# Prologue of a cross attention without its identity products: query weights ahead of key weights, one context turn a key later

## The chip, the cores and the metric

The kernel runs on one Trainium2 chip, on all eight of its cores. They lie on two dies, cores 0 to 3 and cores 4 to 7. Every core runs the same program on its own inputs, and no core waits for another. A core has TensorE (PE in the profile, PEld for its weight loads), VectorE (DVE), ScalarE (ACT), GpSimd (POOL) and SyncE (SP), which here only issues DMAs. The engines run their own instruction streams and meet through semaphores. The metric is the device time of the slowest core, in microseconds.

## What is computed

Two layers, each of a cross attention, a self mixing and a mixture of experts, on 8 x 64 latent tokens of 256 features and a context of 8 x 1024 tokens. The change lies in the first of the six stages:

```python
x = x + _L0_xattn_ref(_layernorm(x), ctx_1024, cos, sin, ...)

def _L0_xattn_ref(latents, context, cos, sin, ...):
    lat = layer_norm(latents, ln_lat_g, ln_lat_b)
    ctx = layer_norm(context, ln_ctx_g, ln_ctx_b)
    q = (lat @ Wq)                       # 16 heads of 64
    k, v = jnp.split(ctx @ Wkv, 2, axis=-1)
    k = apply_rope(k, cos, sin)
    attn = softmax(clip(q @ k.T * 64 ** -0.5, -11.0, 11.0))
    return (attn @ v) @ Wo + bo
```

Five further stages follow (windowed self attention, experts, cross attention, a decaying convolution with a feed-forward part, experts), and none of them is edited.

## The kernel before

Each core works through the whole first cross attention for all eight batches, and from the second stage on only through its own eighth of the latent tokens. In `cross_attention_0` a *unit* is one batch and one half of the heads: 16 units (`UNITS`), each of eight keys (`ST`). A *pair* is two heads, 128 columns. `("key", n)` stands for one 128 x 512 piece of the projected keys: one pair, one half of the context. It goes through all five engines:

- TensorE, `project_key`: six products of 128 x 512 (L213 to L215, in three parts because context and weights are each split into a high and a low part, `zT_hi`/`zT_lo` and `wk_hi`/`wk_lo`) into one of two PSUM banks. It waits for `key_read` of the key before last, and the first key of a half waits for `zT_ready`.
- ScalarE, `swap_key` (L523, L524): two copies with the halves exchanged into `ksin`, once GpSimd is done with the key before last.
- VectorE, `key_products` (L631, L633): `kcos` and `ksin` with bias and the rope factors. The first of the two counts `key_read`.
- GpSimd, `add_key` (L455): their sum into `keys`.

The other parts of the prologue are `("q", n)`, the query products of one pair (L805; two products, four rows of the trace, then a ScalarE copy L554), `("turn", (half, k))`, four TensorE transposes of the normalised context (L798), followed by ScalarE's `zT_hi` (L516) and VectorE's `zT_lo` (L666), which counts `zT_ready`, `("kbias", half)`, 16 small products with the key weights (L779), and `stats` and `norm` of the next batch's context on VectorE. A tuple written out by hand, `START`, gives the order of these parts, and TensorE, ScalarE, VectorE and GpSimd each walk through it and do their share:

```python
START = (("q", 0), ("q", 1), ("turn", (0, 0)), ("kbias", 0), ("q", 2), ("turn", (0, 1)), ("q", 3), ("key", 0), ("turn", (1, 0)), ("key", 1),
         ("turn", (1, 1)), ("key", 2), ("q", 4), ("key", 3), ("kbias", 1), ("key", 4), ("stats", 0), ("q", 5), ("key", 5), ("stats", 1),
         ("q", 6), ("key", 6), ("q", 7), ("key", 7), ("norm", 0), ("vbias", 0), ("key", 8), ("norm", 1), ("key", 9))
```

Ahead of START, in this order on each engine:

- SyncE issues, one behind the other on one queue, the loads of the small columns, `x`, the two halves of the first context (into `raw`, called room in the profile), the key weights `wk` and the query weights `wq` (L377, L378; both lie in the tile keys, 1 MB each), the rope factors, `wv`, `wo` and smaller ones. Later it reloads `raw` with the context of batch 1, as soon as GpSimd has split it and TensorE has done all four turns.
- GpSimd makes the identity `ident`, then takes roots for the norms and computes `z_lo` (L461), the low part of the context.
- VectorE takes the statistics of `x` and normalises it into `lat` (called mix in the profile, L714), takes those of the context, normalises its first half (L614), splits the first half of the key weights (L699, after `wk_rounded` 1), normalises the second half, splits the second.
- ScalarE computes the filter's small columns, copies the turned latents into `latT` (L492, called mix too), rounds the key weights into `wk_hi` (L496, after `wk_loaded`), rounds the two halves of the context into `z_hi` (L509), and then begins START with the copies of query 0 and 1.
- TensorE runs `keep_clock` with 36 products of the identity with itself, waits for `lat`, turns it (L786, eight transposes), runs six more identity products, waits for `latT` and `wq`, and begins START.

The helper is

```python
def keep_clock(nc, bank, ident, n):
    for _ in range(n):
        nc.tensor.matmul(bank[:, 0:P], ident[:], ident[:], start=True, stop=True)
```

Its results are overwritten by the first real product of that bank. Later stages call it too, and those calls stay. Behind START, TensorE's loop over the units does in each step one score (L828), one key two steps ahead, and one weighing of the values (L213 to L215 again, on `p_hi`, `p_lo`, `z_hi`, `z_lo`).

Of the kernel before, what the change touches and what calls it, by code (L numbers as in the profile page):

```python
# [17 lines left out]
P = 128  # L18
# [64 lines left out]
def program(nc, A):  # L83
    ctx = ExitStack()
    with ctx:
# [40 lines left out]
        with ExitStack() as own:  # L126
            cross_attention_0(own, nc, A, sb, sem, c)
# [31 lines left out]
# [4 lines that stand above are left out]
# [99 lines left out]
def cross_attention_0(own, nc, A, sb, sem, c):  # L262


    x, ident, ps = c.x, c.ident, c.ps
# [15 lines left out]
    q = sb("q", [P, NPAIR, B, N], own)  # L281
# [4 lines left out]
    wq, wk = (keys[1][:].rearrange("p a s -> p (a s)")[:, i * KT * H * DH:(i + 1) * KT * H * DH].rearrange("p (k n) -> p k n", k=KT)  # L286
              for i in range(2))
    kbias = sb("kbias", [P, NPAIR], own)
# [30 lines left out]
    mix_ps = [ps[:, 4, :], ps[:, 5, :]]  # L319
# [8 lines left out]
    wq_loaded = sem("wq_loaded"); wk_loaded = sem("wk_loaded"); wvo_loaded = sem("wvo_loaded")  # L328
# [15 lines left out]
    def halves(hf):  # L344
        return slice(hf * (ST // 2), (hf + 1) * (ST // 2))
# [13 lines left out]
    def key_ahead(u, t):  # L359
# [4 lines left out]


    START = (("q", 0), ("q", 1), ("turn", (0, 0)), ("kbias", 0), ("q", 2), ("turn", (0, 1)), ("q", 3), ("key", 0), ("turn", (1, 0)), ("key", 1),
             ("turn", (1, 1)), ("key", 2), ("q", 4), ("key", 3), ("kbias", 1), ("key", 4), ("stats", 0), ("q", 5), ("key", 5), ("stats", 1),
             ("q", 6), ("key", 6), ("q", 7), ("key", 7), ("norm", 0), ("vbias", 0), ("key", 8), ("norm", 1), ("key", 9))

    with nc.Block() as block:  # L370
        @block.sync
        def _(sp):
            sp.dma_start(c.cols[:], A["cols"]).then_inc(cols_loaded, 16)
            sp.dma_start(x[:], A["x"].rearrange("(t two) n d -> (two n) t d", two=2)).then_inc(x_loaded, 16)
            for hf in range(2):
                sp.dma_start(raw[:, halves(hf)], ctx_d[0][:, halves(hf)]).then_inc(first_loaded[hf], 16)
            sp.dma_start(wk, A["wk_pairs"].rearrange("(k p) n -> p k n", p=P)).then_inc(wk_loaded, 16)  # L377
            sp.dma_start(wq, A["wq_pairs"].rearrange("(k p) n -> p k n", p=P)).then_inc(wq_loaded, 16)  # L378
            sp.dma_start(cosT[:], A["cosT"]).then_inc(rope_loaded, 16)
            sp.dma_start(sinT[:], A["sinT"]).then_inc(rope_loaded, 16)  # L380
            sp.dma_start(wv[:], A["wv"].rearrange("(k p) n -> p k n", p=P)).then_inc(wvo_loaded, 16)
            sp.dma_start(wo[:], A["L0_xattn_Wo"].rearrange("(k p) n -> p k n", p=P)).then_inc(wvo_loaded, 16)
            sp.dma_start(bo[:], A["rows"][:, ROW_AT["L0_xattn_bo"]:ROW_AT["L0_xattn_bo"] + D].to_broadcast([P, D])).then_inc(bo_loaded, 16)
            for dst, name in ((c.fold, "fold"), (c.causal, "causal")):
                sp.dma_start(dst[:], A[name]).then_inc(c.sa_loaded, 16)
            sp.dma_start(c.sa_wgate[:], A["L0_attn_Wgate"].rearrange("(k p) n -> p k n", p=P)).then_inc(c.sa_loaded, 16)

            def spread_denominators(u):

                sp.wait_ge(mix_copied, KT * (u + 1))  # L390
                if u >= 4:
                    sp.wait_ge(out_mm, u // 4)
                pairs = slice((u % 2) * HALF, (u % 2 + 1) * HALF)
                sp.dma_start(den_rows[u:u + 1], mix[0:1, 0, 8 * (u % 2):8 * (u % 2) + 8, (u // 2) % 2, :]).then_inc(den_stored, 16)
                sp.wait_ge(den_stored, 16 * (u + 1))
                sp.dma_start(den_few[:], den_rows[u].rearrange("h n -> (h n)").rearrange("(p m) -> p m", p=P)).then_inc(den_gathered, 16)
                sp.wait_ge(few_ready, u + 1)
                sp.dma_start(rden_rows[u].rearrange("h n -> (h n)").rearrange("(p m) -> p m", p=P), rden_few[:]).then_inc(rden_stored, 16)
                sp.wait_ge(rden_stored, 16 * (u + 1))
                heads = rden_rows[u:u + 1].rearrange("o (j a) n -> o a j n", a=2)  # L400
                for a in range(2):
                    sp.dma_start(rden[64 * a:64 * a + 64, pairs, (u // 2) % 2, :],
                                 heads[:, a].to_broadcast([64, HALF, N])).then_inc(den_spread, 16)

            for b in range(1, B):

                sp.wait_ge(z_split, 2 * b)
                sp.wait_ge(z_turned, 2 * KT * b)
                sp.dma_start(raw, ctx_d[b]).then_inc(ctx_loaded, 16)
                if b >= 2:  # L410
                    spread_denominators(2 * b - 4)
                    spread_denominators(2 * b - 3)

            sp.wait_ge(z_split, 2 * B)
            sp.wait_ge(z_turned, 2 * KT * B)
            sp.dma_start(c.pick, A["pick"]).then_inc(c.sa_loaded, 16)
            sp.dma_start(c.sa_wqk, A["L0_attn_Wqk"].rearrange("(k p) n -> p k n", p=P)).then_inc(c.sa_loaded, 16)
            sp.dma_start(c.sa_wproj, A["L0_attn_Wproj"].rearrange("(k p) n -> p k n", p=P)).then_inc(c.sa_loaded, 16)
            for u in range(UNITS - 4, UNITS - 1):
                spread_denominators(u)  # L420
# [347 lines left out]
        @block.tensor  # L768
        def _(pe):
            pe.wait_ge(consts_made, 1)  # L770
            keep_clock(nc, mix_ps[0], ident, 36)

            def offset_products(w, half):

                for pair in range(HALF * half, HALF * (half + 1)):
                    for k in range(KT):
                        for a in range(2):
                            at = pair * P + 64 * a
                            last = nc.tensor.matmul(tail_ps[64 * a:64 * a + 64, pair:pair + 1], w[:, k, at:at + 64], c.col("L0_xattn_ln_ctx_b", k),  # L779
                                                    start=k == 0, stop=k == KT - 1)  # L780
                return last

            pe.wait_ge(lat_ready, 1)
            for k in range(KT):
                for t in range(TT):
                    last = nc.tensor.transpose(keys_ps[k][:, t * P:(t + 1) * P], lat[:, t, k * P:(k + 1) * P], ident[:])  # L786
                last.then_inc(lat_turned, 1)
            keep_clock(nc, mix_ps[0], ident, 6)
            pe.wait_ge(latT_ready, KT)
            pe.wait_ge(wq_loaded, 16)  # L790

# [114 lines left out]
            for u in range(UNITS):  # L906
                for t in range(ST):

                    n = u * ST + t
# [1227 lines left out]
```

## Time and profile before

| | us |
|---|---|
| median of three runs | 804.42 |
| the three runs | 802.37, 804.42, 862.64 |
| the profiled execution, its own time | 803.41 |
| its span on the slowest core (core 4) | 801.7 |
| spans of the eight cores | 779.1 to 801.7 |
| busy on core 4: PE, DVE, ACT, POOL | 767.9, 551.1, 411.2, 225.4 |

The span runs from the first to the last instruction of a core; the execution's own time has 1.7 us more around it. The profile is of one execution, and its numbers are compared with each other and not with the median. The granted clock is the share of TensorE's full 2.4 GHz that the chip let through; it is given for stretches of time. Starts are counted from the start of the span of the core in question. A matmul of 32-bit numbers stands as two rows in the trace, and products overlap, so the duration of one is longer than its distance to the next.

### The profile page before, as it was taken

Reading aid. Unit: us, or ns where it says so; the run is one execution under the profiler, and the core shown is the slowest. Engines: PE = TensorE matmul, PEld = TensorE weight load, DVE = VectorE, ACT = ScalarE, POOL = GpSimd, SP = SyncE. Lnnn points to the kernel's source line nnn. Section 1 sums busy time; section 2 is a strip of 40 time slices with the busy share of each in tenths; the row PEclk is TensorE's granted clock in tenths of the full one; section 3 lists DMA queues with packets and bytes.
Section 4 is the critical chain, followed back from the end, with each engine's and each line's share of the span. In section 5 each row is a group of like instructions: output and inputs, shape, how many; then the busy total and the mean of one; then the engine's idle time right before and its main releaser. Section 6 shows DMA issues by size and latency. Waiting matters only on the chain. (4 is left out here: it accounts for less than half of the span.)

```text
span 801.7 us, 12141 instructions; the slowest of 8 cores (779.1 to 801.7 us)
## 1 busy us (share of the span) xinstructions
PE 767.9 (96%) x4398; PEld 612.5 (76%) x4398; DVE 551.1 (69%) x1091; ACT 411.2 (51%) x729; POOL 225.4 (28%) x237
## 2 busy tenths in 40 slices
PE   7899999999999999999999999999988989978897
PEld 7567888888888888888888888888766456656844
DVE  5569778869978988996997996766465534323432
ACT  3556555665755676675676665665411513220231
POOL 2344234334324434432443432342024100000000
PEclk9788888889999999999999999999999999999999
DMA  8410010010011001001002001000049996993920
GB/s 250 123 38 1 1 54 7 2 60 7 2 22 39 8 8 53 8 8 54 8 1 60 8 1 59 3 8 7 8 109 305 317 301 221 314 295 105 303 77 4
DMA packets 56203, 65.29 MB, mean 81 GB/s; under 512 B 14968, under 2 KB 48200, under 8 KB 56016
## 3 DMA queue, kind: packets, MB, share of 16 engines
q1 hardware_dynamic: 56144, 64.52, 26.4%
q8 instruction: 35, 0.57, 0.3%
q14 instruction: 24, 0.20, 0.1%
HBM read 64.38 MB, written 0.13 MB: 80 GB/s over the span
## 5 line engine op out<-in xcount | busy, mean ns | idle before, releaser
L455 POOL TENSOR_TENSOR keys<-kcos,ksin 128x512 f32<-128x512 f32 x128 | 167.8, 1311 | 322.0 <-DVE ksin L633 322.0
L532 ACT ACTIVATE p_hi<-clipped 128x512 fp32r<-128x512 f32 x128 | 81.1, 633 | 182.6 <-DVE clipped L642 182.6
L828 PEld LDWEIGHTS ps<-qblk,keys 128*128 128x128 f32 x1024 | 138.1, 198 | 15.2 <-POOL keys L455 2.3
L828 PE MATMUL ps<-qblk,keys 128*128 128x128 f32 x1024 | 141.2, 283 | 1.4 <-POOL keys L455 1.4
L642 DVE TENSOR_SCALAR clipped<-ps 128x512 f32<-128x512 f32 x128 | 87.6, 685 | 60.6 <-PE ps L828 59.8
L213 PE MATMUL ps<-zT_hi,wk_hi 128*128 128x512 f32 x256 | 117.0, 457 | 0.8 <-DVE kcos L631 0.7
L213 PE MATMUL ps<-p_hi,z_hi 128*128 128x512 f32 x256 | 104.8, 410 | 1.0 <-ACT mix L546 0.9
L631 DVE SCALAR_TENSOR_TENSOR kcos<-ps,kbias,cosT 128x512 f32<-128x512 f32 x128 | 94.8, 741 | 14.1 <-ACT ksin L524 14.0
L214 PE MATMUL ps<-p_lo,z_hi 128*128 128x512 f32 x256 | 103.6, 405 | 0.0
L215 PE MATMUL ps<-p_hi,z_lo 128*128 128x512 f32 x256 | 103.5, 404 | 0.0
L215 PE MATMUL ps<-zT_hi,wk_lo 128*128 128x512 f32 x256 | 103.3, 404 | 0.0
L214 PE MATMUL ps<-zT_lo,wk_hi 128*128 128x512 f32 x256 | 103.3, 404 | 0.0
L650 DVE TENSOR_TENSOR p_lo<-ps,p_hi 128x512 fp32r<-128x512 f32 x128 | 87.3, 682 | 13.5 <-ACT ps L533 13.5
L633 DVE SCALAR_TENSOR_TENSOR ksin<-ksin,kbias_swap,sinT 128x512 f32<-128x512 f32 x128 | 95.3, 744 | 0.0
L523 ACT COPY ksin<-ps 64x512 f32<-64x512 f32 x128 | 74.7, 583 | 9.3 <-PE ps L215 5.7
L533 ACT ACTIVATE ps<-clipped 128x512 f32<-128x512 f32 x128 | 74.8, 585 | 0.0
L524 ACT COPY ksin<-ps 64x512 f32<-64x512 f32 x128 | 74.0, 578 | 1.5
L213 PEld LDWEIGHTS ps<-p_hi,z_hi 128*128 128x128 f32 x256 | 49.7, 194 | 14.7 <-DVE p_lo L650 2.4
L215 PEld LDWEIGHTS ps<-p_hi,z_lo 128*128 128x128 f32 x256 | 49.7, 194 | 11.8
L215 PEld LDWEIGHTS ps<-zT_hi,wk_lo 128*128 128x128 f32 x256 | 50.3, 196 | 10.9
L213 PEld LDWEIGHTS ps<-zT_hi,wk_hi 128*128 128x128 f32 x256 | 50.9, 199 | 8.8 <-issue 1.7
L214 PEld LDWEIGHTS ps<-p_lo,z_hi 128*128 128x128 f32 x256 | 49.6, 194 | 10.4
(335 smaller groups left out, 963.3 us busy)
## 6 DMA issues: line engine op xcount, KB each, us to landing
room<-in_ctx SPq DMA_DIRECT2D x11, 1024.0 KB, 5.8
x_rawT<-in_ctx_T SPq DMA_DIRECT2D x8, 1024.0 KB, 11.4
up_a<-in_L_ffn_w SPq DMA_DIRECT2D x8, 512.0 KB, 11.1
down_a<-in_L_ffn_w SPq DMA_DIRECT2D x8, 512.0 KB, 13.1
x_raw<-in_ctx SPq DMA_DIRECT2D x4, 1024.0 KB, 11.9
up_a<-in_L_ffn_W SPq DMA_DIRECT2D x3, 1024.0 KB, 13.2
down_a<-in_L_ffn_W SPq DMA_DIRECT2D x3, 1024.0 KB, 12.5
up_c<-in_L_ffn_W SPq DMA_DIRECT2D x3, 1024.0 KB, 17.1
```

The lines of the kernel that those rows point to most:

```text
L213: nc.tensor.matmul(out, w[0], m[0], start=start, stop=False)
L214: nc.tensor.matmul(out, w[0], m[1], start=False, stop=False)
L215: return nc.tensor.matmul(out, w[1], m[0], start=False, stop=stop)
L455: nc.gpsimd.tensor_tensor(out=keys[u % 2][:, t % HALF, (t // HALF) * HS:(t // HALF + 1) * HS], in0=kcos[t % 2][:], in1=ksin[t % 2][:], op= ...
L523: nc.scalar.copy(ksin[t % 2][0:64], keys_ps[t % 2][64:128])
L532: nc.scalar.activation(p_hi[n % NH][:], clipped[n % 2][:], ACT.Exp, scale=DH ** -0.5)
L533: nc.scalar.activation(score_ps[t % 2], clipped[n % 2][:], ACT.Exp, scale=DH ** -0.5).then_inc(exp_done, 1)
L631: nc.vector.scalar_tensor_tensor(out=kcos[t % 2][:], in0=keys_ps[t % 2], scalar=kbias[:, pair:pair + 1], in1=cosT[:, at], op0=ALU.add, op1 ...
L633: nc.vector.scalar_tensor_tensor(out=ksin[t % 2][:], in0=ksin[t % 2][:], scalar=kbias_swap[:, pair:pair + 1], in1=sinT[:, at], op0=ALU.add ...
L642: nc.vector.tensor_scalar(clipped[n % 2][:], score_ps[t % 2], top, -top, ALU.min, ALU.max).then_inc(clip_done, 1)
L650: nc.vector.tensor_tensor(out=p_lo[n % NH][:], in0=score_ps[t % 2], in1=p_hi[n % NH][:].bitcast(F32), op=ALU.subtract).then_inc(p_split, 1)
L828: last = nc.tensor.matmul(score_ps[t % 2][:, j * P:(j + 1) * P], keys[u % 2][:, j, t * P:(t + 1) * P], qblk[u % 2][:, j].rearrange("p a n ...
```

## The change

The 36 and the 6 identity products ahead of and behind the turn of the latents are gone. SyncE issues the load of the query weights before that of the key weights. In START, the last turn of the first batch's context, `("turn", (1, 1))`, stands behind key 2 instead of ahead of it, on all engines that walk through START.

```diff
-             ("turn", (1, 1)), ("key", 2), ("q", 4), ("key", 3), ("kbias", 1), ("key", 4), ("stats", 0), ("q", 5), ("key", 5), ("stats", 1),
+             ("key", 2), ("turn", (1, 1)), ("q", 4), ("key", 3), ("kbias", 1), ("key", 4), ("stats", 0), ("q", 5), ("key", 5), ("stats", 1),
...
+            sp.dma_start(wq, A["wq_pairs"].rearrange("(k p) n -> p k n", p=P)).then_inc(wq_loaded, 16)
             sp.dma_start(wk, A["wk_pairs"].rearrange("(k p) n -> p k n", p=P)).then_inc(wk_loaded, 16)
-            sp.dma_start(wq, A["wq_pairs"].rearrange("(k p) n -> p k n", p=P)).then_inc(wq_loaded, 16)
...
             pe.wait_ge(consts_made, 1)
-            keep_clock(nc, mix_ps[0], ident, 36)
-
             def offset_products(w, half):
...
                 last.then_inc(lat_turned, 1)
-            keep_clock(nc, mix_ps[0], ident, 6)
             pe.wait_ge(latT_ready, KT)
             pe.wait_ge(wq_loaded, 16)
```

TensorE, from its first instruction to query 2, before (ident is the identity, mix the latents and their transpose, keys the two weight tiles, room the context):

```order
L768 UNCONDITIONAL_BRANCH
L162 MATMUL ps<-ident 128x128 x36
L786 MATMUL ps<-ident,mix 128x128 x8
L162 MATMUL ps<-ident 128x128 x6
L805 MATMUL ps<-mix,keys 128x512 x4
L798 MATMUL ps<-ident,room 128x128 x4
L779 MATMUL ps<-cols,keys 64x1 x16
L805 MATMUL ps<-mix,keys 128x512 x2
```

and after, where the lines below L770 are numbered two or three lower:

```order
L768 UNCONDITIONAL_BRANCH
L784 MATMUL ps<-ident,mix 128x128 x8
L802 MATMUL ps<-mix,keys 128x512 x4
L795 MATMUL ps<-ident,room 128x128 x4
L777 MATMUL ps<-cols,keys 64x1 x16
L802 MATMUL ps<-mix,keys 128x512 x2
```

Nothing stands any more ahead of the turn of the latents, or between it and the queries; the order of the real work is the same.

ScalarE, from the copies of key 1 to those of key 3, as a piece of the difference:

```order
 L523 COPY ksin<-ps 64x512
 L524 COPY ksin<-ps 64x512
-L516 CAST zT_hi<-ps 128x512
-L523 COPY ksin<-ps 64x512
-L524 COPY ksin<-ps 64x512
+L523 COPY ksin<-ps 64x512
+L524 COPY ksin<-ps 64x512
+L516 CAST zT_hi<-ps 128x512
 L554 COPY q<-ps 128x512
 L523 COPY ksin<-ps 64x512
```

The first two rows are those of key 1; the fourth `zT_hi` has moved behind the two copies of key 2, and TensorE's turn and VectorE's `zT_lo` move in the same way. On SyncE the two loads exchange places:

```order
-L377 DMA keys<-in_wk_pairs 128x2x1024
-L378 DMA keys<-in_wq_pairs 128x2x1024
+L377 DMA keys<-in_wq_pairs 128x2x1024
+L378 DMA keys<-in_wk_pairs 128x2x1024
 L379 DMA cosT<-in_cosT 128x1024
 L380 DMA sinT<-in_sinT 128x1024
```

All that comes behind them on the queue stays as it was.

## Rows read from the trace of the kernel before

**Rows 1.** The cores: span and mean granted TensorE clock of each.

```profile
core 3: 783.1 us, clock 0.999
core 4: 801.7 us, clock 0.958
core 5: 798.7 us, clock 0.958
```

**Rows 2.** The page, core 4: busy time; granted clock in 40 slices, in tenths.

```profile
PE 767.9 (96%) x4398; PEld 612.5 (76%) x4398; DVE 551.1 (69%) x1091; ACT 411.2 (51%) x729; POOL 225.4 (28%) x237
...
PEclk9788888889999999999999999999999999999999
```

**Rows 3.** Stretches of core 4: busy time by engine, then clock, DMA share, GB/s.

```profile
2.00:4.00 2.00, 1.94 (x9) 1.94 (x10) 0.64 (x4) 0.77 (x1) 0.22 (x4) 1.00 0.65 150
22.00:24.00 2.00, 2.00 (x35) 1.60 (x35) 2.00 (x3) 0.00 (x0) 1.30 (x1) 0.89 0.90 256
```

**Rows 4.** Timelines around 60 us: first score product of core 4, then of core 5.

```profile
61.41 1.36 PE L828 MATMUL ps<-qblk,keys 128*128 128x128 f32 x8 [0.21 <-POOL keys L455]
...
59.30 1.36 PE L828 MATMUL ps<-qblk,keys 128*128 128x128 f32 x8 [0.20 <-POOL keys L455]
```

**Rows 5.** Timeline of TensorE, core 4: start, duration, instruction, [idle before <-releaser].

```profile
2.06 11.05 PE L162 MATMUL ps<-ident 128*128 128x128 f32 x72 [2.06 <-POOLq L430]
14.30 1.09 PE L786 MATMUL ps<-ident,mix 128*128 128x128 f32 x8 [1.20 <-DVE mix L714]
...
17.96 3.67 PE L805 MATMUL ps<-mix,keys 128*128 128x512 f32 x8 [1.23 <-DMA keys<-in_wq_pairs]
...
23.05 2.39 PE L805 MATMUL ps<-mix,keys 128*128 128x512 f32 x4
27.50 0.72 PE L798 MATMUL ps<-ident,room 128*128 128x128 f32 x4 [2.06 <-DVE zT_lo L666]
28.05 3.45 PE L805 MATMUL ps<-mix,keys 128*128 128x512 f32 x4
...
31.72 0.44 PE L214 MATMUL ps<-zT_lo,wk_hi 128*128 128x512 f32 x1
```

**Rows 6.** Timeline of core 4, ScalarE and VectorE, 15 to 24 us.

```profile
15.00 1.45 ACT L492 ACTIVATE mix<-ps,cols 128x512 f32<-128x512 f32 x2 [8.29 <-PE ps L786]
...
16.34 2.18 ACT L496 ACTIVATE wk_hi<-keys,cols 128x1024 fp32r<-128x1024 f32 x2
...
19.61 1.04 ACT L509 CAST z_hi<-room 128x1020 fp32r<-128x1020 f32 x1 [1.09 <-DVE room L614]
...
20.69 3.41 DVE L614 TENSOR_SCALAR room<-room,ctx_mv,ctx_rstd 128x256 f32<-128x256 f32 x4
```

**Rows 7.** DMA issues of core 4: KB each, us from issue to landing.

```profile
keys<-in_wk_pairs SPq DMA_DIRECT2D x1, 1024.0 KB, 11.8
keys<-in_wq_pairs SPq DMA_DIRECT2D x1, 1024.0 KB, 14.5
```

**Rows 8.** Timeline of TensorE, core 0: the first eight rows of query products.

```profile
17.77 5.37 PE L805 MATMUL ps<-mix,keys 128*128 128x512 f32 x8 [2.07 <-DMA keys<-in_wq_pairs]
```

**Rows 9.** A stretch of core 0, columns as in rows 3.

```profile
20.00:22.00 2.00, 2.00 (x4) 0.90 (x3) 2.00 (x2) 0.00 (x0) 2.00 (x1) 0.50 1.03 350
```

**Rows 10.** Timeline of TensorE, core 5: second context turn, and a product of key 0.

```profile
26.71 0.72 PE L798 MATMUL ps<-ident,room 128*128 128x128 f32 x4 [1.14 <-DVE zT_lo L666]
...
29.63 0.43 PE L214 MATMUL ps<-zT_lo,wk_hi 128*128 128x512 f32 x1
```

**Rows 11.** Timeline of core 4, 34 to 39 us.

```profile
34.55 0.75 DVE L631 SCALAR_TENSOR_TENSOR kcos<-ps,kbias,cosT 128x512 f32<-128x512 f32 x1 [4.99 <-ACT ksin L524]
...
36.04 1.30 POOL L455 TENSOR_TENSOR keys<-kcos,ksin 128x512 f32<-128x512 f32 x1 [8.45 <-DVE ksin L633]
...
36.71 0.72 PE L798 MATMUL ps<-ident,room 128*128 128x128 f32 x4 [1.39 <-DVE zT_lo L666]
...
38.84 2.27 PE L805 MATMUL ps<-mix,keys 128*128 128x512 f32 x4
```

## The prediction

> **What bounds the kernel now.** I read the cores first, since the time is that of the slowest one. Core 4 ends at 801.7 us, core 5 at 798.7, core 3 at 783.1; the mean granted clock is 0.958 on cores 4 and 5 and 0.999 on core 3 [rows 1]. The page's row of forty slices of 20 us says when on core 4: tenths of 7 or 8 from the second slice to the ninth, 9 after it, so from some 20 to 180 us [rows 2]; the stretch of 22 to 24 us, at 0.89, holds the fall itself [rows 3]. The page has TensorE at 96% busy [rows 2]. So the kernel is TensorE-bound behind a prologue of some 37 us, and a microsecond saved ahead of that should arrive at the end. Two cores of one die, at one clock, show it: the first score product starts at 61.41 us on core 4 and at 59.30 on core 5 [rows 4], 2.1 us apart, and the spans are 3.0 apart: what was lost by then was not made up. The sum is therefore made of delays on core 4's TensorE before 62 us.
>
> In the prologue I followed TensorE row by row [rows 5]. The 36 identity products (72 rows of the trace, two a product) run from 2.06 to 13.11 us, while the engine has nothing else. The eight turns of the latents start at 14.30, the six identity products follow, and the first query product starts at 17.96, after 1.23 us of waiting for the query weights. Query 2 ends at 25.44; then TensorE waits 2.06 us for the first zT_lo and goes on at 27.50.
>
> **The change, part by part.** *The 42 identity products.* All of them lie in time that TensorE would spend waiting (for lat, then for wq), so taking them off saves nothing by itself. What they may have done is keep the clock up. Nothing ran before them on TensorE, and at first they are slow: nine rows over 2 to 4 us [rows 3] (the column of the granted clock reads 1.00 there), where 72 in 11.05 us make 13 in 2 us on the mean. Without them the turns of the latents begin after 14 us of nothing, so I count them at half the clock: 1.09 us from 14.30 becomes some 2. ScalarE's two latT copies (1.45 us from 15.00, [rows 6]) then end near 17.1 instead of 16.45, the second one waiting for the last four turns.
>
> *The query weights ahead.* The wait that ends at 17.96 shows the landing of the query weights, 14.5 us after their issue; the key weights, issued just ahead, took 11.8 [rows 7], so they were there some 3 us earlier, near 14.7. The loads are equal in size and issued back to back, so I let them exchange landings. The queries then wait for latT and start at 17.1, 0.9 earlier than 17.96. Their eight rows take 3.67 us at the full clock. Core 0 shows the other case: six identity products, 2.07 us of idling, then the same eight rows in 5.37 us [rows 8] with the granted clock at 0.50 over 20 to 22 us [rows 9]; that is 1.2 GHz, half of 2.4. Wholly at half speed they would take 6.9 (twice the 3.45 of four rows at 28.05, [rows 5]). I take 5.4, the nearest row, because that core too began after idling. The end of the queries moves by +0.9 us; the bounds are -0.9 (full clock) and +2.4 (half throughout). Behind them stand one turn, the first key offsets and query 2, and then the 2.06 us wait. So the cost is 0. If query 2 is at half speed too (3.45 for 2.39), the bound becomes 3.5 late, less 2.06: 1.4 on the path.
>
> The wait that ends at 27.50 belongs to the other engines. VectorE's second half of the norm takes 3.41 us from 20.69, with GpSimd at work beside it [rows 6]; then come ScalarE's rounding and its copies, and VectorE's zT_lo, which releases the turn. The key weights, later now, hold ScalarE's wk_hi, which started at 16.34: it starts at 17.9, and its two pieces (2.18 us) end at 20.1, where the rounding of the context stood ready at 19.61. That rounding and the GpSimd work behind it come 0.5 us later. VectorE needs the first half of wk_hi, there at 19.0, only after its first half of the norm, and it gets more of the second half done before GpSimd starts; I leave 0.1 us of the 0.5, bounds 0 and 0.5. Core 5, whose zT_lo came 0.8 earlier (its turn starts at 26.71, [rows 10]), loses more by a landing at the same time, up to 0.8, but it has 3.0 us in hand.
>
> *The clock after the wait.* On core 4 the granted clock falls again: the turn at 27.50 and four rows of query 3 lead to a product at 31.72, 4.22 us later [rows 5]. On core 5 the same way takes 29.63 less 26.71, 2.92 us [rows 10], after an idle of only 1.14. So 1.3 us on core 4 is lost to half speed after an idle of 2.06. With query 2 ending 0.9 later, the idle shrinks to about 1.2, near core 5's; I take the 1.3 as gained, with 0 as the other bound, since core 0's fall came after 2.07 of idling.
>
> *The turn one key later.* After key 1 TensorE waits 1.39 us for the third zT_lo, turns at 36.71 and only then does key 2 [rows 11]. Key 2 needs just that VectorE has read key 0: kcos, 34.55 + 0.75 = 35.30. It now fills the wait. The turn comes at about 36.95, and query 4 at 37.4 instead of 38.84. That is 1.4 us. Next late could be key 4, which needs the fourth zT_lo: ScalarE's swap of key 2 waits for GpSimd's key 0 (36.04 + 1.30 = 37.34), ends at 38.6, VectorE's two products end at 40.0, zT_lo at 40.7. TensorE comes to key 4 at about 42.3, so 1.6 us of cover remain. The reload of the context, which waits for that turn on SyncE's queue, is issued some 0.3 us later; VectorE reads it only after key 4 in the order of START, so I count nothing for it. Bounds: -1.6 (the wait and the tail of the product ahead of it) and 0.
>
> Sum for core 4: 801.7 + 0 + 0.1 - 1.3 - 1.4 = 799.1; core 5 by the same way is 798.7 + 0.8 - 1.4 = 798.1, so core 4 stays the slowest. The profiled execution took 803.41 for its span of 801.7, and the median is 1.0 above that: 801.8.
>
> The page "TensorE: Matmul & The Clock Gate" of the Trainium skill (Why this matters for your kernels) speaks against the change: it would have the engine warmed by matmuls ahead of the work that counts. By that rule the 42 products are worth the difference of the two clocks on the queries, 1.7 us between the two rows named above, and by the trace those 1.7 us end in a wait; the sum would be the same.
>
> **The rivals.** *A: the die keeps its clock.* Cores 4 and 5 were at full clock when the queries began, and some 5 us on it fell to 0.81. On the other die core 0 stood at 0.50 just then, and that die never fell (core 3: 0.999). If cores of a die that set in together at full speed bring the fall about, the changed kernel, in which every core begins its queries at half clock, may be spared it. Then the slowest core is like core 3: 783.1 less its own gain in the turn, taken as 1.4, plus 1.7 and 1.0: 784. Against it: it is one execution, and the later start may only move the fall.
> The same page of the Trainium skill (Part 1) has a peak-current limit that takes a die to 13/16 once three of its cores run dense matmuls, while the load lasts. Core 4's 0.81 agrees; that core 3 stays at 0.999 under the same load, and that core 4 is at 9 tenths or more after the ninth slice, does not. By the rule alone, A would not happen.
> *B: the turn's gain is eaten* by the chain swap, kcos, ksin, GpSimd add, which already takes turns with TensorE around 40 us: then 803.2. Against it stand the 1.6 us of cover.
> *C, slower: half clock outlasts its cover.* If the clock is still low when query 2 ends, that is if it ends after 27.5, TensorE is 1.4 late, key 0 runs at half speed too (six products 0.26 apart become 0.52, +1.6), and the 1.3 is not gained: 801.7 + 0.1 + 3.0 - 1.4 = 803.4, or 806.1 with the 2.7 on top. For it speaks that the turns are short and TensorE does little before 17 us; against it core 0, whose eight rows took less than 6.9 us, so that its clock was back before they ended.
> *D: a longer or double fall of the clock*, as one of the three runs of before, 862.64, may have had. No row prices it; nothing ties it to the change.
>
> **How the numbers follow.** Forecast 0.47, A 0.23, B 0.14, C 0.10, D 0.06. The forecast's own range is 801 to 805, from its bounds: 0.3 less with the longer gap and no delay of the context, 3.1 more without both gains and with the 0.5. The range must reach to A, since leaving it out would leave out 0.29: 781 to 807, with some room under 784 for cores as early as core 0. Two per cent (about what a measurement of this kernel can tell from no change) is 16 us, so only A is faster by that and only D slower: 0.23, 0.71, 0.06.
>
> **What the profile after would show.** TensorE's first product near 14.3 and at half pace; the first query product near 17 and waiting for ScalarE, not for a DMA; query 2 ending near 26.4 with about 1 us of waiting behind it; no product of 0.8 us around 28 to 31; no wait between key 1 and key 2; query 4 near 36.2 on core 4 (38.84 less 2.7, plus 0.1). The prediction is wrong if the first zT_lo comes over 1 us later, if key 4 waits for the fourth zT_lo, or if the granted clock of the die differs.

## The result, and the profile after

The changed kernel takes 785.56 us (median of four executions, 784.45 to 785.71), the kernel before 803.52 in the same measurement: a ratio of 0.9773, 95% interval 0.9749 to 0.9797. That is 18 us, in a change that touches the first 40 us of the program. The ratios here leave out executions in which the clock of one die stood clearly below that of the other; since that clock is what this study turns on, the text below counts it, execution by execution.

The cores come first, as in [rows 1] (span and mean granted TensorE clock of each, changed kernel):

```profile
core 3: 776.6 us, clock 0.996
core 4: 781.0 us, clock 0.995
core 5: 776.6 us, clock 0.999
...
core 7: 784.0 us, clock 0.995
```

Core 4 went from 801.7 to 781.0 us, and its mean clock from 0.958 to 0.995. The page's slices of the slowest core, now core 7, show the same:

```profile
PE 739.4 (94%) x4314; PEld 584.4 (75%) x4314; DVE 549.9 (70%) x1091; ACT 411.3 (52%) x729; POOL 225.1 (29%) x237
...
PE   2999999999999999999999999999989899979897
...
PEclk9999999999999999999999999999999999999999
```

No slice is under 9 tenths; in [rows 2] eight were. TensorE's busy time on the slowest core fell by 28.5 us, from 767.9 to 739.4, although the 84 rows taken out made up only 12.6 us of it (11.05 in [rows 5], and 1.50 for the six products). So most of the time did not come out of the prologue; it is the clock of the 160 us behind it. The kernel before shows the same by itself: its cores 4 to 7, at a mean clock of 0.958 or 0.959, spanned 797.1 to 801.7 us, and its cores 0 to 3, at 0.993 to 0.999, 779.1 to 783.1. In the changed kernel all eight lie between 776.6 and 784.0. The end of the fall on core 4 before (stretches as in [rows 3]):

```profile
180.00:182.00 2.00, 2.00 (x13) 1.82 (x13) 0.90 (x2) 0.18 (x1) 0.26 (x1) 0.81 0.00 0
...
183.00:184.00 1.00, 1.00 (x6) 0.82 (x5) 1.00 (x4) 0.99 (x2) 0.81 (x1) 1.00 0.00 0
```

The prologue itself, core 4, TensorE (answers to [rows 5]):

```profile
14.41 1.94 PE L784 MATMUL ps<-ident,mix 128*128 128x128 f32 x8 [14.41 <-DVE mix L714]
...
17.22 6.42 PE L802 MATMUL ps<-mix,keys 128*128 128x512 f32 x8 [0.87 <-ACT mix L492]
...
25.03 1.98 PE L802 MATMUL ps<-mix,keys 128*128 128x512 f32 x4
...
27.51 0.63 PE L795 MATMUL ps<-ident,room 128*128 128x128 f32 x4 [0.50 <-DVE zT_lo L666]
27.97 1.88 PE L802 MATMUL ps<-mix,keys 128*128 128x512 f32 x4
```

The turn of the latents takes 1.94 us instead of 1.09 and the eight query rows 6.42 instead of 3.67. These durations are what shows the half clock (four rows wholly at half speed took 3.45 in [rows 5]); the column of the granted clock reads 1.00 for this core from 16 to 24 us. The wait that ended the queries' row before, for the query weights, is now one for ScalarE. All of the delay ends in the wait for zT_lo, which has shrunk from 2.06 to 0.50 us: the second context turn starts at 27.51, before at 27.50. ScalarE and VectorE of core 4 (answers to [rows 6]):

```profile
17.92 2.19 ACT L496 ACTIVATE wk_hi<-keys,cols 128x1024 fp32r<-128x1024 f32 x2 [0.75 <-DMA keys<-in_wk_pairs]
...
20.01 1.02 ACT L509 CAST z_hi<-room 128x1020 fp32r<-128x1020 f32 x1
20.70 3.40 DVE L614 TENSOR_SCALAR room<-room,ctx_mv,ctx_rstd 128x256 f32<-128x256 f32 x4
```

wk_hi now waits for the key weights, starts 1.6 us later and holds back the rounding by 0.4; VectorE's norm starts and ends where it did. The loads did exchange their landings, within 0.6 us (core 4; 11.8 and 14.5 in [rows 7]):

```profile
keys<-in_wq_pairs SPq DMA_DIRECT2D x1, 1024.0 KB, 12.4
keys<-in_wk_pairs SPq DMA_DIRECT2D x1, 1024.0 KB, 14.4
```

And the turn one key later, core 4 (answers to [rows 11]):

```profile
33.56 0.50 PE L213 MATMUL ps<-zT_hi,wk_hi 128*128 128x512 f32 x1 [0.49 <-DVE kcos L631]
...
35.06 0.60 PE L795 MATMUL ps<-ident,room 128*128 128x128 f32 x4
35.50 1.88 PE L802 MATMUL ps<-mix,keys 128*128 128x512 f32 x4
```

Key 2 starts after 0.49 us of waiting for kcos, where a wait of 1.39 stood, and the turn behind it starts at once. Query 4 is at 35.50 instead of 38.84. The first score of cores 4 and 5 (answers to [rows 4]) comes 5.8 and 4.3 us earlier. That is more than the 2.7 us that the prediction counted for core 4, and the clock is in it: before, both cores ran at 0.81 from 23 us on.

```profile
55.65 1.16 PE L825 MATMUL ps<-qblk,keys 128*128 128x128 f32 x8 [0.49 <-POOL keys L455]
...
55.05 1.16 PE L825 MATMUL ps<-qblk,keys 128*128 128x128 f32 x8 [0.48 <-POOL keys L455]
```

### The profile page after: what moved, and what is told of

Its sections match the earlier page's. It is cut to its first block and busy times, and to the rows that moved or that the text cites. A ratio compares the mean times of both kernels' runs of the same rounds, so it can differ in the third digit from the quotient of the medians.

```text
span 784.0 us, 11974 instructions; the slowest of 8 cores (776.6 to 784.0 us)
## 1 busy us (share of the span) xinstructions
PE 739.4 (94%) x4314; PEld 584.4 (75%) x4314; DVE 549.9 (70%) x1091; ACT 411.3 (52%) x729; POOL 225.1 (29%) x237
## 5 line engine op out<-in xcount | busy, mean ns | idle before, releaser
L825 PEld LDWEIGHTS ps<-qblk,keys 128*128 128x128 f32 x1024 | 132.9, 191 | 15.6 <-POOL keys L455 2.5
L825 PE MATMUL ps<-qblk,keys 128*128 128x128 f32 x1024 | 136.1, 276 | 1.6 <-POOL keys L455 1.6
L213 PE MATMUL ps<-zT_hi,wk_hi 128*128 128x512 f32 x256 | 112.5, 439 | 2.0 <-DVE kcos L631 1.8
L213 PE MATMUL ps<-p_hi,z_hi 128*128 128x512 f32 x256 | 103.0, 402 | 1.6 <-ACT mix L546 1.2
L214 PE MATMUL ps<-p_lo,z_hi 128*128 128x512 f32 x256 | 101.8, 398 | 0.0
L215 PE MATMUL ps<-p_hi,z_lo 128*128 128x512 f32 x256 | 101.6, 397 | 0.0
L215 PE MATMUL ps<-zT_hi,wk_lo 128*128 128x512 f32 x256 | 100.4, 392 | 0.0
L214 PE MATMUL ps<-zT_lo,wk_hi 128*128 128x512 f32 x256 | 100.3, 392 | 0.0
L215 PEld LDWEIGHTS ps<-p_hi,z_lo 128*128 128x128 f32 x256 | 48.2, 188 | 11.8
L213 PEld LDWEIGHTS ps<-zT_hi,wk_hi 128*128 128x128 f32 x256 | 48.5, 190 | 10.5 <-DVE kcos L631 3.2
L215 PEld LDWEIGHTS ps<-zT_hi,wk_lo 128*128 128x128 f32 x256 | 48.0, 188 | 10.7
```

The source lines that it names most:

```text
L213: nc.tensor.matmul(out, w[0], m[0], start=start, stop=False)
L214: nc.tensor.matmul(out, w[0], m[1], start=False, stop=False)
L215: return nc.tensor.matmul(out, w[1], m[0], start=False, stop=stop)
L825: last = nc.tensor.matmul(score_ps[t % 2][:, j * P:(j + 1) * P], keys[u % 2][:, j, t * P:(t + 1) * P], qblk[u % 2][:, j].rearrange("p a n ...
```

## The experiments

Each execution lists span and mean granted clock of every core. Cores 0 and 1, 2 and 3, 4 and 5, 6 and 7 move together in them, so I count a *pair* of cores as fallen when one of its cores is under 0.985. An *undisturbed* core is one at 0.985 or more, and the mean span of those cores measures an edit apart from the clock. The limit has a price. From a mean of 0.996, a fall to 0.81 pulls a core under 0.985 only if it lasts some 45 us (an estimate: 0.011 of 781 us, by the 0.19 that is lost), so shorter falls aren't counted, and long half clock can count as one. *Fallen* below means this mean, and *fall* a stretch at 0.81 in a profile. The runs were made in four sets, each on a chip of its own; "before" is the kernel before on the same chip in the same set.

| run | set | executions | with a fallen pair | fallen pairs | median us | before: median us, executions with a fallen pair |
|---|---|---|---|---|---|---|
| e1 no 36 | 1 | 6 | 5 | 8 of 24 | 803.50 | 804.71, 19 of 19 |
| e2 no 6 | 1 | 10 | 8 | 14 of 40 | 804.43 | same |
| e3 loads only | 1 | 12 | 12 | 25 of 48 | 806.58 | same |
| e4 turn only | 1 | 5 | 5 | 14 of 20 | 808.07 | same |
| e5 no 42 | 2 | 11 | 0 | 0 of 44 | 787.27 | 787.70, 6 of 35 |
| e6 changed kernel | 2 | 13 | 2 | 4 of 52 | 786.00 | same |
| e7 changed + 36 | 2 | 10 | 1 | 1 of 40 | 786.66 | same |
| e8 no 42, turn | 2 | 12 | 2 | 4 of 48 | 786.91 | same |
| e9 changed kernel | 3 | 6 | 0 | 0 of 24 | 784.98 | 803.32, 10 of 11 |
| e10 no 42 | 3 | 6 | 0 | 0 of 24 | 786.47 | same |
| e11 changed + 36 | 4 | 6 | 5 | 15 of 24 | 802.31 | 804.63, 17 of 17 |
| e12 no keep_clock at all | 4 | 12 | not counted | all means under 0.985 | 803.79 | same |

The theory named 1 in the expectations was rival A of the prediction: the fall comes when cores set in together with the queries at full clock.

**e1**, the products ahead of the turn away:

```diff
-            keep_clock(nc, mix_ps[0], ident, 36)
```

> The kernel before without the 36 identity products ahead of the latents' turn; the six behind it, the load order and START are as before. Theory 1 (the fall of a die's clock to 0.81 comes when its cores set in together with the query products at full clock): the turn and the six products are then the first work and end near 16, at half clock; the queries begin about 2 us later, still at half clock, so no die falls and the time is 784 to 788. Theory 2 (the fall comes from anything else in the program or the chip, and the 36 products have no part in it): 801 to 804, as before. Theory 3 (the load order or the turn did it): the same 801 to 804.

Five of six executions had a fallen pair, one was at 787.65. Fewer pairs fell than in the kernel before (8 of 24 against 53 of 76), and still the median is the old one. The six products do more than expected: TensorE is at full clock when the queries start, 3.60 to 3.83 us for the eight rows on five of eight cores. In the same profiled execution no pair fell. So cores that set in at full clock don't bring the fall about every time. The kernel before said so already: on its die that never fell, cores 1 and 3 took the eight rows in 3.67 us, at full clock.

**e2**, the products behind the turn away:

```diff
-            keep_clock(nc, mix_ps[0], ident, 6)
             pe.wait_ge(latT_ready, KT)
```

> The kernel before without the six identity products behind the latents' turn; the 36 ahead of it stay. Theory 1: between the turn's end near 15.2 and the queries at 17.9 TensorE idles 2.7 us instead of 1.2 to 2.1; if the clock has gone down by then on most cores, no die falls: 784 to 788; if it is still up on three or four cores of a die, that die falls: 801 to 804, and the products' rows tell which (3.7 us for the first eight query rows at full clock, 5.4 or more with half clock). Theory 2: 801 to 804 whatever the rows say.

By its own test theory 1 fails here. On all eight cores of the profiled execution the eight query rows take 5.7 to 6.5 us, and yet pairs fall in eight of ten executions. Stretches of core 4 (busy time of PE, PEld, DVE, ACT, POOL, then clock, DMA share, GB/s) show when:

```profile
18.00:20.00 2.00, 2.00 (x3) 0.93 (x4) 2.00 (x4) 1.04 (x1) 0.20 (x1) 0.50 0.96 336
...
39.00:40.00 1.00, 1.00 (x14) 0.59 (x12) 0.35 (x1) 0.20 (x2) 0.57 (x1) 1.00 0.97 336
40.00:41.00 1.00, 1.00 (x31) 0.98 (x28) 0.00 (x0) 0.99 (x2) 0.72 (x1) 0.85 0.06 19
...
199.00:200.00 1.00, 1.00 (x6) 0.87 (x5) 0.96 (x3) 0.03 (x1) 0.00 (x0) 0.81 0.00 0
200.00:201.00 1.00, 1.00 (x5) 0.80 (x5) 1.00 (x2) 1.00 (x2) 0.00 (x0) 0.99 0.00 0
```

Half clock during the queries, full clock at 39 us, the fall within 40 to 41, the end at 200: some 160 us, as from 23 to 182.5 in the kernel before, only later. The later start is not tied to the half clock: in e3, with all 42 products and the queries at full clock on core 5, cores 4 and 5 fall from 40 to 200 as well.

**e3**, the loads exchanged, all products kept:

```diff
-            sp.dma_start(wk, ...)
             sp.dma_start(wq, ...)
+            sp.dma_start(wk, ...)
```

> The kernel before with only the two loads exchanged: query weights ahead of key weights, all 42 identity products kept. Theory 1: the queries follow the six identity products at once, at full clock, on all cores, also on those that idled 2 us in the kernel before; so the fall comes at least as often, perhaps on both dies: 802 or more, up to 862 as in one run of before. Theory 3 (the load order keeps the die from falling): 784 to 787.

All twelve executions had a fallen pair, so the load order doesn't keep the clock up. It is also slower by itself: ratio 1.0041 (1.0022 to 1.006), and undisturbed cores have 783.0 us (48 of them) against 781.2. TensorE of core 3 in this run, which kept its clock from the 0.81, shows why:

```profile
15.75 3.63 PE L805 MATMUL ps<-mix,keys 128*128 128x512 f32 x8
...
20.77 1.98 PE L805 MATMUL ps<-mix,keys 128*128 128x512 f32 x4
...
26.88 0.79 PE L798 MATMUL ps<-ident,room 128*128 128x128 f32 x4 [4.12 <-DVE zT_lo L666]
27.45 3.46 PE L805 MATMUL ps<-mix,keys 128*128 128x512 f32 x4
```

The queries start two microseconds earlier, at full clock, and all of it is spent in the wait for zT_lo, 4.12 us here. Behind this wait query 3 takes 3.46 us, the time of half clock, where the changed kernel's took 1.88. One of the 25 fallen pairs is of the other kind: core 2 of the profiled execution has a mean of 0.981 and no stretch at 0.81, but three of 4 us at 0.50, from 604 to 616 us.

**e4**, the turn behind key 2, nothing else:

```diff
-             ("turn", (1, 1)), ("key", 2), ("q", 4), ...
+             ("key", 2), ("turn", (1, 1)), ("q", 4), ...
```

> The kernel before with only the fourth context turn moved behind key 2. Theory 1 and 2: the fall stays, and the move saves the wait behind key 1, 1.4 us of 803.5: about 802. If the turn's move kept the die from falling: 785 to 787. If its gain is eaten further on: 803.5.

The falls stay, in all five executions. The expected 802 did not come; the median of 808.07 is not read as a cost of the turn: five executions, each with two to four fallen pairs, leave the ratio unclear. The twelve undisturbed cores have 780.1 us against 781.2. The profile shows the fall by pairs. Core 2 first, then core 6 and core 7 of the same execution, over 22 to 24 us:

```profile
20.00:22.00 2.00, 2.00 (x8) 0.94 (x7) 2.00 (x1) 0.00 (x0) 2.00 (x1) 1.00 1.01 335
22.00:24.00 2.00, 2.00 (x37) 1.62 (x36) 2.00 (x4) 1.09 (x2) 0.08 (x1) 0.85 1.01 281
24.00:26.00 2.00, 1.85 (x4) 0.45 (x2) 0.63 (x2) 1.90 (x7) 1.97 (x1) 0.81 0.87 221
```

```profile
22.00:24.00 2.00, 2.00 (x38) 1.67 (x37) 2.00 (x3) 0.00 (x0) 1.47 (x1) 1.00 0.93 229
```

```profile
22.00:24.00 2.00, 2.00 (x22) 1.11 (x20) 2.00 (x4) 1.02 (x2) 0.15 (x1) 1.00 0.92 310
```

Cores 2 to 5, two on either die, fell within the same 2 us; 0, 1, 6 and 7 did the same work and didn't.

**e5 to e8** ran on a chip on which the kernel before itself stood at 787.7 us. e5 is both deletions and nothing more, e6 the changed kernel, e7 the changed kernel with the call of 36 put back, e8:

```diff
-            keep_clock(nc, mix_ps[0], ident, 36)
...
-            keep_clock(nc, mix_ps[0], ident, 6)
...
-             ("turn", (1, 1)), ("key", 2), ("q", 4), ...
+             ("key", 2), ("turn", (1, 1)), ("q", 4), ...
```

> The kernel before without any of the 42 identity products; loads and turn as before. Theory 1b, as the first four runs left it (each part of the identity products adds to the chance that a pair of cores falls to 0.81: 51 of 76 pairs fell with all 42, 8 of 24 with 6, 14 of 40 with 36): without them no pair or nearly none falls, 784 to 788, and undisturbed cores have the mean span of the kernel before, 781.2. If the load order or the turn is needed as well for a quiet clock, some pairs still fall: median over 797.

> The changed kernel once more, for a count: 0 of its 16 pairs fell in four executions. Theory 1b: few or none fall here too, 784 to 786. If that was luck, at a chance of a third per pair as in the kernels with some of the products, several pairs fall and the median is over 797.

> The changed kernel with the 36 identity products put back ahead of the latents' turn. Theory 1b: a third or more of the pairs fall, 800 to 805, though the load order and the turn are the new ones. If the load order or the turn were the cause of the quiet clock: 784 to 787.

> The kernel before without the 42 products and with the turn one key later; the key weights still load first. Theory 1b: no fall, and on undisturbed cores the turn's 1.4 us: a mean span near 780, as in the changed kernel (780.0), median 784 to 786. If the load order is a loss of its own (the run with the loads alone had undisturbed cores at 783.0 against 781.2), this is 1 to 2 us faster than the changed kernel; if it is a gain of 0.9 at the start of the queries, that much slower.

(The 51 of 76 pairs in the first of them is a miscount; it is 53.) The ratios to the kernel before are 1.0003 (0.9992 to 1.0013), 0.999 (0.997 to 1.001), 0.9999 (0.9985 to 1.0013) and 0.9987 (0.997 to 1.0003). So the 2.3% is not a property of the change alone: on this chip the whole change is worth 0.1%, if that. Each chip was used in one set only, so nothing tells the chip from the moment; "chip" below stands for both. It also means that e7 can't answer what it was asked. But the chip's calm makes the small terms readable, as mean spans of undisturbed cores: before 781.5 (253 cores), without the 42 products 781.9 (88), with the turn as well 780.65 (88), with the loads as well 780.7 (96), and that with 36 products again 781.65 (79). The turn's place saves 1.2 us, and the load order does nothing once the products are gone. The products' own price is not settled: taking all 42 out of the kernel before costs 0.4 us, putting 36 back into the changed one costs 1.0.

The profiles of this set show something that the means hide: falls to 0.81 with no identity product ahead of them. In e5 and e8 cores 6 and 7 have one of some 15 us, from 643 to 659 us. In e6, the changed kernel, cores 0 and 1 fell in the prologue, with the eight query rows at 6.59 us on core 0, so mostly at half clock, and cores 2 and 3 fell near 750 us and stayed down to the end of their work. Core 0:

```profile
22.00:24.00 2.00, 2.00 (x6) 0.82 (x5) 2.00 (x3) 0.00 (x0) 1.52 (x1) 0.90 0.94 283
24.00:26.00 2.00, 2.00 (x38) 1.78 (x37) 1.52 (x3) 1.64 (x3) 0.52 (x1) 0.81 1.04 331
...
50.00:51.00 1.00, 1.00 (x4) 0.70 (x4) 1.00 (x4) 0.18 (x1) 1.00 (x1) 0.85 0.00 0
51.00:52.00 1.00, 1.00 (x5) 0.45 (x3) 0.89 (x10) 0.98 (x2) 0.15 (x1) 1.00 0.00 0
```

It starts where the fall of the kernel before started, at 23 us, and ends after 28 us instead of 160. Its mean clock is 0.991, and none of these pairs counts as fallen. So the 42 products are not needed for a fall at 23 us.

**e9 and e10** repeat the changed kernel and e5, and met a chip of the first kind.

> The changed kernel a third time, in the hope of a chip on which the kernel before shows pairs of cores at 0.81 for 160 us in nearly every execution, as in the first measurement and in the first four experiments, and not of the kind of the second four, where it stood at 787.7 without them. If the chip is of the first kind: by theory 1b few pairs fall here, 784 to 787 against some 803; if the change has no part in the quiet clock, 801 to 804 too. If the chip is of the second kind: a ratio of 0.998 to 1.000, from the turn.

> The kernel before without the 42 identity products, loads and turn as before, a second time. On a chip of the first kind theory 1b has it at 785 to 789 like the changed kernel; if the products only share in the cause, between 787 and 804 with part of the executions slow, as the run without the 36 had it. On a chip of the second kind: a ratio of 1.000, as in the run e5.

Here the kernel before had a fallen pair in ten of eleven executions. Neither of the two others had one in six; with the four executions of the first measurement that makes ten for the changed kernel. Taking out the 42 products is enough: 786.47 against 803.32 us on the same chip. The profiles of e9, e10 and the first measurement, each without the products, show no fall on any core, short or long. The other two edits are worth 1.7 us on undisturbed cores (781.7 to 780.0, 48 cores each), near the 1.2 of the other chip.

**e11 and e12** met a third chip of the first kind. e11 is e7 again; e12 is the changed kernel without the 15 other calls of `keep_clock`, all in the later stages:

```diff
-            keep_clock(nc, ps[:, 7, :], ident, 8)
...
-            keep_clock(nc, ps[:, 7, :], ident, 16)
...
-            keep_clock(nc, ps[:, 7, :], ident, 18)
...
```

> The changed kernel with the 36 identity products put back, a second time. On a chip of the first kind (before near 803): if the 36 products by themselves bring falls of the clock, as they seemed to in the run without the six (14 of 40 pairs), a good part of the executions is near 803; if the load order or the turn, beside the missing six, is enough for a quiet clock, all are at 785 to 787. On a chip of the second kind (before near 787.7): 786 to 787, as in the run e7, and nothing is told apart.

> The changed kernel without any identity product, also without the 15 calls that stand in the later stages and around their starts. If those calls do there what they were written for, the later stages lose by half clock after their waits: some 2 to 10 us slower than the changed kernel on undisturbed cores (mean 780.0). If they are as idle as the 42, the same 780; if they bring late falls of the clock (two pairs fell near 700 us in the profiles of e2 and e3), those are gone.

e11 answers what e7 left: with the 36 products back, five of six executions have fallen pairs, with the load order and the turn of the changed kernel in place. The comparison is with ten executions of the changed kernel in two other measurements, none of them with a fallen pair; on this chip it wasn't run. Its profile has a late one too. Core 7, stretches:

```profile
578.00:582.00 4.00, 3.54 (x37) 1.89 (x36) 2.25 (x7) 1.59 (x3) 2.76 (x16) 0.99 0.83 221
582.00:584.00 2.00, 2.00 (x19) 1.72 (x15) 1.48 (x3) 0.00 (x0) 1.45 (x8) 0.81 0.97 298
...
742.00:744.00 2.00, 1.86 (x17) 1.67 (x15) 1.82 (x10) 0.00 (x0) 0.00 (x0) 1.00 0.89 275
```

It starts at 582 us, in the self attention behind the first cross attention, and lasts 160 us again.

e12 missed its expectation upwards: 803.79 us median, 799.80 at best, no core of its twelve executions at the 780.0 it was measured by. Its profiled execution has spans of 788.4 to 798.0. Core 0, the stage before last:

```profile
720.00:730.00 10.00, 3.83 (x11) 1.32 (x9) 6.09 (x15) 0.35 (x1) 1.08 (x2) 0.74 0.29 90
730.00:740.00 10.00, 2.27 (x8) 1.48 (x9) 6.13 (x24) 2.20 (x5) 0.54 (x1) 0.50 0.97 287
740.00:750.00 10.00, 7.73 (x46) 6.96 (x45) 1.19 (x4) 2.64 (x9) 0.53 (x1) 0.90 1.04 363
```

In the changed kernel the granted clock of core 0 is 1.00 in all of 710 to 740 us. The profiled execution of e12 has no fall to 0.81. Six of the other eleven may have one: in them both cores of a pair have means under 0.945, where the pairs of the other six are at 0.956 to 0.968, and they take 804.93 to 809.65 us and, one, 879.54. No trace of them was kept, so what they are stays open. They too lack the 42 products. Against the six others, 799.8 to 802.64 us, the helper's other calls can be priced. So the helper that costs 18 us in the prologue, on chips of the first kind, earns some 15 in the later stages (799.8 at best against the 785 of the changed kernel in two other measurements; it wasn't run on this one). That what follows a wait there has no other wait behind it would explain the difference; it is not shown.

By its medians the changed kernel is the fastest of all on each chip on which it ran.

## Why the prediction missed its likeliest case

**The time.** 785.56 us lies in the range 781 to 807, but not in the forecast's own 801 to 805, and 801.8 is 16 us off. What came is the time of rival A, put at 784 and at 0.23, and it came with another mechanism than A's; that the range holds it was luck in that sense. One of the prediction's own signs of being wrong came too: the granted clock of the die differs. The step that failed is the one at the end of "What bounds the kernel now": having found that the 0.81 of core 4 lies between some 20 and 180 us (23 and 182.5 in finer stretches), I made the sum "of delays on core 4's TensorE before 62 us" and took those 160 us over unchanged. They were the largest term, about 20 us (core 4 went from 801.7 to 781.0), and the edit acted on them.

**Rival A** had the right edit and the wrong reason. On chips of the first kind none of the 16 executions that lack the products and keep the later calls (10 of the changed kernel, 6 of e10) had a fallen pair, and of the 22 with 36 or 6 of them (e1, e2, e11) 18 had. But it isn't that cores set in together at full clock: in e2 they set in at half clock, and cores 4 and 5 fell at 40 us, in e1 most set in at full clock and in the profiled execution none fell, and in e6 cores 0 and 1 set in at half clock without any product and fell at 23 us, if only for 28. So the products make long falls frequent on these chips; they aren't the only thing that brings a fall. What ties identity products at 2 to 13 us to a fall at 23, 40 or 582 us is open. In the first set fewer products went with fewer fallen pairs (53 of 76 with 42, 14 of 40 with 36, 8 of 24 with 6), but the kernel before alone ranges from 19 of 44 in the third set to 53 of 76, and e11 has 15 of 24 with 36; what is clear is only some against none, 0 of 64. That e10 and the kernel before ran on one chip (0 of 24 against 19 of 44) is the strongest of it.

**The rules of the Trainium skill.** The "TensorE: Matmul & The Clock Gate" page of the Trainium skill (Why this matters for your kernels) would warm the engine ahead of the work that counts; the prediction had that the gain would end in a wait, and the rows agree (6.42 us for 3.67, and the wait 0.50 for 2.06). In the later stages, by e12, the rule holds: there the calls are worth some 15 us. The peak-current limit of its Part 1 takes a whole die while the load lasts. Of that, the 0.81 agrees; in e4 a pair fell beside a pair of its die that didn't, and the falls that a profile shows whole last 15, 28 or 160 us under a load that goes on. Three executions (882.87, 883.34 and 891.62 us) have a whole die at means of 0.81 to 0.83, near what a 0.81 held for the whole program would give; no trace of them was kept.

**The 42 products at nothing on the path:** by e5 their absence loses 0.4 us (781.5 to 781.9), by e10 0.2 (781.6 to 781.7), and by e6 and e7 36 of them cost 1.0. So nothing, to within 1 us. The prediction was right in this, for the cores that kept their clock.

**The start of the queries:** forecast at 17.1, came at 17.22, waiting for ScalarE. The eight rows took 6.42 us on core 4, forecast 5.4 with 6.9 as the bound. Over the eight cores of the profiled execution they took 5.15 to 6.42, so the value was the low end, and the cover of 2.06 was used up but for 0.50.

**The key weights behind:** wk_hi forecast at 17.9, came at 17.92; the rounding 20.1 against 20.01. I left 0.1 us of the delay; VectorE's zT_lo shows nothing of it.

**The clock after the wait:** no product of 0.8 us stands at 28 to 31 us any more, as forecast, but the die's clock changed as well, and the 1.3 us can't be read apart.

**The turn one key later:** forecast 1.4 us, measured 1.2 (781.86 to 780.65, e5 to e8). Not in the forecast is the 0.49 us for which key 2 now waits for kcos: at the full clock key 1 ends sooner, and VectorE's reading of key 0 comes last. Whether it is what is missing isn't shown. Query 4 came at 35.50 us, forecast near 36.2. Key 4 did not wait for the fourth zT_lo: on core 4 that ends at 38.87 us and key 4 starts at 39.72, so rival B is out. Query 2 ended at 27.01 on core 4, forecast near 26.4, and before the 27.5 of rival C, with the clock back up: C is out too.

## What to carry to other kernels

When a clock granted below full speed covers 160 us of a profile, it is a term of the sum like any other: ask what the edit does to it, and measure on more than one chip, as the same edit gave 2.3% on one and 0.1% on another. Products that keep TensorE busy ahead of a wait have to be tested place by place: here 42 of them sped up a row by 2.8 us that another wait took back, and went with a long fall of the clock on three chips of four, while 15 calls further on were worth some 15 us. A load that is moved ahead of another earns nothing if it only lengthens the next wait, and costs if the clock goes down in it. A mean clock over a whole program hides short falls (0.991 with 28 us at 0.81), so a count by means has to be checked in stretches.

## What the runs showed of the hardware

- The granted clock falls to 0.81 for both cores of a pair (0 and 1, 2 and 3, ...), in the prologue within some 2 us of each other by their own starts, while the other pair of the die can stay at 1.00 (e4, cores 6 and 7).
- A fall often lasts 160 us (23 to 182.5 us before, 40 to 200 in e2 and e3, 582 to 742 in e11), but not always: 28 us on cores 0 and 1 in e6, some 15 us on cores 6 and 7 in e5 and e8.
- It depends on the chip, or on the moment at which the chip was used. The kernel before had a fallen pair in 46 of 47 executions on three chips; on a fourth in six of 35, five of them of the kind below.
- In some executions all four cores of one die have means of 0.81 to 0.94. On the fourth chip these were five of the kernel before (827.96 to 858.60 us), two of the changed kernel (816.00 and 882.87) and two of e8 (873.43 and 883.34), each with the other die untouched. They occur on the other chips too: 839.52, 885.75 and 891.62 us in the first set and 825.55 in the third, all of the kernel before, and 879.54 of e12. No trace of one was kept, so whether the clock goes lower than 0.81 or stays there longer isn't shown. The change doesn't guard against it, and nothing here tells its cause.
